# First attention: scores multiplied over all 128 rows of Q, with K kept once per head and zero elsewhere

**Trace summary.** One profiled execution on the slowest core, in us unless ns is written; L12 is line 12 of the kernel. 1 busy time (PEld: TensorE's weight loads), 2 busy tenths in 40 slices (PEclk: granted clock), 3 DMA queues, 4 the chain that ended last, 5 costly groups with the idle time before them and its releaser, 6 DMA issues. The chain is left out here.

```text
span 4312.6 us, 158783 instructions
## 1 busy us (share of the span) xinstructions
PE 3882.3 (90%) x66896; PEld 2713.4 (63%) x66896; DVE 3020.3 (70%) x6190; ACT 2583.8 (60%) x4965; POOL 2674.5 (62%) x2263
## 2 busy tenths in 40 slices
PE   7988793699999999999999767999999999999996
PEld 5655561466766667676666534666667676666664
DVE  5456576677777777777777447777777787777773
ACT  3335361466667666666766424667676676666663
POOL 2039093676777667676766326766767677676762
PEclk7569896799999999999999858999999999999998
DMA  3000000132333333333333201323333233332222
GB/s 98 1 1 1 1 1 0 38 84 74 91 83 81 82 77 81 85 81 82 82 83 85 56 0 44 96 65 92 81 80 89 72 89 81 83 78 76 74 64 55
DMA packets 303235, 276.85 MB, mean 64 GB/s; under 512 B 158136, under 2 KB 201664, under 8 KB 302528
## 3 DMA queue, kind: packets, MB, share of 16 engines
q1 hardware_dynamic: 302528, 266.68, 24.3%
HBM read 51.58 MB, written 1.05 MB: 12 GB/s over the span
## 5 line engine op out<-in xcount | busy, mean ns | idle before, releaser
L1434 PE MATMUL PS<-l_wqkv,XNT 128*128 128x512 f32 x768 | 386.5, 626 | 1.6 <-issue 1.6
L1428 PE MATMUL PS<-l_wqkv,XNT 128*128 128x512 f32 x768 | 381.0, 619 | 2.0 <-issue 1.0
L1421 PE MATMUL PS<-l_wqkv,XNT 128*128 128x512 f32 x768 | 366.8, 601 | 6.4 <-DVE l_UQ L1703 2.7
L1576 ACT ACTIVATE m_sq<-PS 128x512 f32<-128x512 f32 x384 | 225.8, 595 | 198.3 <-PE PS L1428 161.3
L1576 ACT ACTIVATE l_sq<-PS 128x512 f32<-128x512 f32 x384 | 225.9, 595 | 194.4 <-PE PS L1428 159.4
L1842 POOL TENSOR_TENSOR m_Pm<-m_Pm,m_rs 128x1024 f32<-128x1024 f32 x96 | 182.7, 1903 | 238.5 <-DVE m_rs L1713 238.5
L1842 POOL TENSOR_TENSOR l_Pm<-l_Pm,l_rs 128x1024 f32<-128x1024 f32 x96 | 182.7, 1903 | 234.8 <-DVE l_rs L1713 234.8
L1700 DVE TENSOR_TENSOR m_QR<-PS,l_rot 128x512 f32<-128x512 f32 x192 | 131.8, 687 | 164.7 <-ACT m_sq L1576 158.5
L1700 DVE TENSOR_TENSOR l_QR<-PS,l_rot 128x512 f32<-128x512 f32 x192 | 131.8, 687 | 163.4 <-ACT l_sq L1576 157.2
L1731 DVE TENSOR_TENSOR XN<-PS,XN 128x128 f32<-128x128 f32 x192 | 56.2, 293 | 268.5 <-PE PS L1480 268.4
L1837 POOL TENSOR_TENSOR m_QR<-m_QR,m_UQ 128x1024 f32<-128x1024 f32 x96 | 227.7, 2372 | 19.5 <-DVE m_UQ L1703 19.5
(11 more groups left out here) (373 smaller groups left out, 11306.7 us busy)
## 6 DMA issues: line engine op xcount, KB each, us to landing
l_V<-l_Vt SPq DMA_DIRECT2D x576, 128.0 KB
m_V<-m_Vt SPq DMA_DIRECT2D x576, 128.0 KB
l_V<-l_Vt SPq DMA_DIRECT2D x384, 64.0 KB
m_V<-m_Vt SPq DMA_DIRECT2D x384, 64.0 KB
l_wqkv<-l_wqkv_dram SPq DMA_DIRECT2D x144, 128.0 KB, 2.4
l_rot<-l_rot_dram SPq DMA_DIRECT2D x48, 256.0 KB, 4.0
l_wo<-l_wo_dram SPq DMA_DIRECT2D x24, 256.0 KB, 3.5
l_w<-l_w_dram SPq DMA_DIRECT2D x12, 341.0 KB
```

Of the source, the lines that this page charges most:

```text
L1421: te.matmul(PS[:, b, :], tile_T(n), weights(n, b * 512, (b + 1) * 512), start=True, stop=True).then_inc(q_pr)
L1428: te.matmul(PS[:, 2 + b, :], tile_T(n), weights(n, INNER + b * 512, INNER + (b + 1) * 512), start=True, stop=True).then_inc(k_pr)
L1434: m = te.matmul(PS[:, r, :], tile_T(n), wv, start=True, stop=True)
L1576: ac.activation(sq[:, c, b * 512:(b + 1) * 512], PS[:, 2 * c + b, :], ACT.Square).then_inc(sq_out)
```

**Starting point.**

| what | us |
|---|---|
| median of 3 executions (lowest, highest) | 4314.91 (4314.45, 4320.63) |
| the profiled execution: its time | 4313.86 |
| its span | 4312.6 |
| score matmuls (line 326), first and last start from the start of the span | 28.5 and 230.9 |
| granted TensorE clock in each 12 us window from 69 to 249 | 0.50 |
| granted TensorE clock, 20 to 45, then 45 to 57, then 57 to 69 | 0.86, 1.00, 0.75 |
| PE busy, 69 to 237, in windows of 12 us | 12.00 in all but one (11.33) |
| in the first 400 us: DVE's reductions of the scores (line 467), idle for the score matmuls before them | 60.0 |
| in the first 400 us: POOL's masked K (line 515), 16 times, busy and idle before | 23.5 and 160.4 |

**Computes.**

```python
W, H = (64, 16)          # window, heads
dh = D // H              # 128 // 16 = 8
q = x @ Wq.T + bq
k = x @ Wk.T + bk
v = x @ Wv.T + bv
...
idx = jnp.arange(C)[:, None] * W + jnp.arange(2 * W)[None, :]
kc = kp[:, idx].reshape(B, C, 2 * W, H, dh)
vc = vp[:, idx].reshape(B, C, 2 * W, H, dh)
qc = q.reshape(B, C, W, H, dh)
scores = jnp.einsum('bcqhd,bckhd->bchqk', qc, kc) * scale
scores = jnp.where(valid[None, :, None, None, :], scores, jnp.float32(-1000000000.0))
attn = jax.nn.softmax(scores, axis=-1)
out = jnp.einsum('bchqk,bckhd->bcqhd', attn, vc).reshape(B, L, D)
return out @ Wo.T + bo
```

**Change tried.**

`headmask` becomes 128 x 16, and `kTm` holds 16 copies of K instead of four, copy `h` with all 128 rows zero except the 8 rows of head `h`. The score matmuls take all 128 rows of Q with four of the copies, in place of 32 rows with the four. Their number, their order, their outputs and their 512 columns stay as they are. The multiplication that makes `kTm` on GpSimd goes from 4 x 192 to 16 x 192 elements per partition.

```diff
-                headmask = sl("headmask", P, 4)
+                headmask = sl("headmask", P, A_H)
...
-                kTm = sl("kTm", P, 2, 4, W_K)
+                kTm = sl("kTm", P, 2, A_H, W_K)
...
                         for c in range(2):
                             for g in (2 * k, 2 * k + 1):
-                                rows = slice(32 * g, 32 * g + 32)
-                                m = te.matmul(PS[A_WIN * c:A_WIN * (c + 1), 4 + g, :], qT[rows, par, A_WIN * c:A_WIN * (c + 1)],
-                                              kTm[rows, par, :, A_WIN * c:A_WIN * c + P], start=True, stop=True)
+                                m = te.matmul(PS[A_WIN * c:A_WIN * (c + 1), 4 + g, :], qT[:, par, A_WIN * c:A_WIN * (c + 1)],
+                                              kTm[:, par, 4 * g:4 * g + 4, A_WIN * c:A_WIN * c + P], start=True, stop=True)
...
-                        gp.tensor_tensor(kTm[:, par, :, :], over(kT[:, :], 1, [P, 4, W_K]),
-                                         over(headmask[:, :], 2, [P, 4, W_K]), ALU.mult).then_inc(km_out)
+                        gp.tensor_tensor(kTm[:, par, :, :], over(kT[:, :], 1, [P, A_H, W_K]),
+                                         over(headmask[:, :], 2, [P, A_H, W_K]), ALU.mult).then_inc(km_out)
...
-    c["a_headmask"] = (np.arange(P)[:, None] % 32 // A_DH == np.arange(4)[None, :]).astype(f)
+    c["a_headmask"] = (np.arange(P)[:, None] // A_DH == np.arange(A_H)[None, :]).astype(f)
```

**After the run.** The kernel now needs 0.74% less time.

The changed kernel takes 4286.26 us (median of 4; 4281.70 to 4290.21) against 4317.77 us (median of 4; 4314.45 to 4322.85) for the kernel before: 31.5 us less, a ratio of 0.9926 with a 95% interval of 0.9908 to 0.9943. The forecast was 4262 us, within 4235 to 4335. Ratios here are taken over the executions within 1.5% of the fastest of their kernel, which leaves out one, the slowest of the third experiment.

A forecast was written before the change was run, and what follows sets the result against it. TensorE was taken to bound the first attention, at half clock from 64 us: 66 us saved there, less 7 for early tiles and 8 at the start, a few given back by the feed-forward: about 53 less, 4262 us, range 4235 to 4335.

The forecast's parts named there:

- the prediction's main rival: First attention: clock falls as before, longer scores paid at half clock, 3.6 us per tile; 4372 us; slower in all 0.28.
- PE bounds the stage, and at half clock: First attention: TensorE busy all of every window, at 1.00 of its clock early, then at 0.50.
- The clock is low because little of the array works: First attention: scores use 32 rows, transposes and products 9 columns; full rows likeliest keep the clock up.
- Two halves of the array run side by side: Scores on 128 rows: two column halves overlap, 1.9 us per eight instructions, 1.8 us more per tile at full clock.
- Masked K grows to 5.9 us: Multiplication on GpSimd (POOL): from 1.47 to about 5.9 us, hidden save some 8 us at the start.
- a later start of 8 us: Start of the first attention: some 8 us of the longer masked K that POOL doesn't hide.
- the four early tiles cost 7 more: First four tiles of the stage, before the stretch at half clock: 7 us more in all.
- A tile takes 9.7 us at full clock: First attention: 7.89 us per tile at full clock plus 1.8 us for longer scores gives 9.7.
- saves 66 us on the stretch at half clock: 64 to 242 us: about 11.6 tiles go from 15.4 to 9.7 us each, saving 66 us.
- the 11.6 tiles of the forecast: Number of tiles the prediction counted in the stretch at half clock, from 64 to 242 us.
- The feed-forward's first matmuls, at half clock before, give back a few us: Feed-forward behind the stage: its first matmuls, now at half clock, give back a few us.
- the 15 of cost: Forecast costs of the change: 7 us for the four early tiles and 8 us for the later start.

The follow-up runs named there:

- the third experiment: Kernel before, with DVE's addition into X moved between the maximum and subtraction of a tile's first half; 4283.93 us, ratio 0.9886.

**Why the prediction was right, with one term too small.**

The main cause of the 31.5 us: with the score matmuls over 128 rows TensorE's clock stays at 1.00 through most of the waits of the stage, and comes back to 1.00 where it has fallen. In the kernel before it fell to 0.50 at the first wait, at 63 us of the span, and stayed there to the end of the stage. With the scores put back on 32 rows and everything else kept, the kernel took 4313.75 us, a ratio of 1.0002 (0.9984 to 1.0021) to the one before: the whole gain was gone. With 64 rows, whose matmuls last as long as those of 128 (1.94 us per eight) but use half the array rows, the clock fell at the first wait and stayed down, and the kernel took 4357.90 us. That is close to what the prediction's main rival had forecast for 128 rows (the longer scores, paid at half clock: 4372).

Point by point:

- *PE bounds the stage, and at half clock.* Right. PE was busy in all of nearly every 12 us window from 69 to 237 us at 0.50, and the gain came from the clock.
- *The clock is low because little of the array works, unlike in the feed-forward stage behind, whose matmuls fill all rows.* Right for what brings the clock back between the waits, as the runs with 32 and 64 rows show. It was incomplete for what takes it down: with 32-row scores and the wait of 1.2 us per tile taken away, the kernel before held 1.00 for four more tiles, until a wait of 0.68 us, and took 4283.93 us. So scores on few rows don't lower the clock alone. Nor do they always keep it down: before the products with V begin, at 42 to 43 us, it came back to 1.00 with 32-row scores. With those products in every tile it never did, in the kernel before or with the scores put back. The prediction read the fall as "PE never idled", but PE was idle for 1.21 us just where it fell, from 62.15 to 63.36 us. The window of 57 to 69 us, busy for 10.79 of 12 us at a mean of 0.75, would have shown it.
- *Two halves of the array run side by side: 1.9 us per eight score instructions, in place of 3.8.* Right: 1.94, where eight at 0.476 us each would be 3.8 us one after another. The Trainium skill, in "TensorE: Matmul & The Clock Gate", Part 3, lists tiles that differ only in their columns as running at the same time. This trace agrees.
- *Masked K grows to 5.9 us, hidden but for a later start of 8 us; the four early tiles cost 7 more.* Nearly: it takes 5.32 us, and PE waits for it once, 2.94 us ahead of the first scores. The start and the four early tiles together cost 7.1 us, as the fifth tile's first scores begin at 66.43 us in place of 59.38; forecast were 15. Part of it was paid back by two things: PE's waits for DVE up to there fell from 4.7 to 1.3 us, and most of the stretch from 36 to 42 us, which stood at 0.50 before, runs at full speed now. (The profile gives 1.00 for all of 20 to 45 us after the change, but its first matmuls last as long as at half clock: a Q projection took 0.79 us at 24.21 us and 0.49 at 37.83.)
- *A tile takes 9.7 us at full clock, which saves 66 us on the stretch at half clock.* This is the term that was mis-sized: 38 us. From the fifth tile's first scores to the end of the stage's last matmul it was 251.9 - 59.4 = 192.5 us before and 220.9 - 66.4 = 154.5 after. A tile takes 11.29 us. The 7.89 us on which 9.7 was built came from a tile so early that the output stages hadn't begun: 0.49 us of matmuls were missing in it (0.33 for the output, 0.16 for its turn), and the wait of 1.20 us for DVE's addition. The sum closes: 7.89 + 2 x 0.85 for the scores + 0.49 + 1.20 = 11.28. Over the 11.6 tiles of the forecast the difference is 18 us. The clock's five falls, which the forecast didn't have, cost some 10.6 us: tiles with one took 1.6 to 3.9 us longer, of which a longer wait is 0.7 us in one of them. By this estimate the two make up the missing 28 us to within one, with smaller terms left aside; one of these is that the sum took 15.4 us for a tile at half clock, where the trace before gives 15.1. With the wait taken out of the changed kernel a tile took 10.03 us, the falls were gone, and it took 4253.89 us.
- *The feed-forward's first matmuls, at half clock before, give back a few us.* No: behind the stage PE is idle for 5.5 us before the first transposes in both kernels, and its next matmuls run at 0.50 in both. The rest of the program took 4060.7 and 4061.3 us.

Put together: 38 us saved less 7.1 lost is 31, as the ends of the stage say. The direction and the part of the full rows held; 28 us of the 66 were not there, and 8 of the 15 of cost were not either. So the gain was 31 us in place of 53.

**What to carry to other kernels.**

- Where PE is busy all the time at half clock, look at two things: the last idle stretch before the clock fell, even one of a microsecond, and how many rows and columns of the array the matmuls behind it use. More zeros in the operands can be the cheaper kernel: here four times the multiplications, at 1.94 in place of 1.09 us per group, took 31.5 us off.
- Read the length of a pipelined step from a tile in which every stage runs. An early one at the other clock lacks both the late stages' work and their waits.
- At the higher clock waits appear that half speed had hidden: PE waited for the addition twice, 1.9 us in all, in the kernel before, and twelve times, 15.1 us, in the changed one. Moving one short DVE operation ahead of a longer one was worth about as much again as the change (4253.89 us in place of 4286.26, in different sessions).

**What the runs showed of the hardware that was not expected.**

- In the kernel before, the granted clock stayed at 0.50 from 69 to 249 us, in 12 us windows of which PE was busy for 12.00 us by the trace in all but two (11.33 and 11.95). The Trainium skill, in "TensorE: Matmul & The Clock Gate", Part 1, says that the clock gate follows how busy PE has been of late. These runs agree only if busy is taken as array at work, not as an instruction under way: the scores with 64 and with 128 rows fill the same 1.94 us per eight, and in the full pipeline only the 128 rows brought 1.00 back.
- The clock can fall after short pauses: 1.21 us in the kernel before, 0.68 us in the one with the addition moved. They need not: after most of the 1.20 us waits of the changed kernel, and after the one of 0.67 us that its version with the addition moved still has, it stayed at 1.00.
- GpSimd's product of 128x3072 elements takes 5.32 us, where one of 128x768 took 1.47: four times the elements for 3.6 times the time.
